# A two-layer graph network on one core: first norm applied with the output, bias as a matrix product, heads summed by one reduction, queries stored once and split at each visit

## The edit

- The first norm is no longer written over x. The layer keeps twice its reciprocal spread (`twice_rstd`), and the output stage multiplies x by it as it adds; the mean is not taken off there, since the last norm takes it off. GpSimd's instructions for it, 37 in the first layer and 12 in the output stage, go.
- `bo` is no longer halved and added to x by GpSimd (49 instructions). It is kept as three bf16 parts in three rows of a tile of zeros, made in the setup by VectorE, and a bf16 product of 128x128 ones with that tile begins each output tile's sum.
- The heads' sum is one reduction over a strided view in place of two additions.
- The table of queries holds H float32 columns in place of a high and a low half of H each. The first layer copies them by ScalarE alone. In the edge stage ScalarE rounds a window's H columns, and VectorE then subtracts to make the low half, once per visit in the second quarter.

```diff
-    q_tab = nc.dram_tensor("q_tab", (NP, 2 * H), F32, kind="Internal").ap()
+    q_tab = nc.dram_tensor("q_tab", (NP, H), F32, kind="Internal").ap()
...
@@ setup, GpSimd and VectorE
-                    nc.gpsimd.tensor_scalar(bo_half[:], bo_rep[:], half_one[:], no_shift[:], ALU.mult, ALU.add).then_inc(half_ready, 1)
+                    for row in (0, 32, 64):
+                        then(nc.vector.tensor_copy(bo_piece[:], bo_rest[:]))
+                        nc.vector.tensor_copy(bo_parts[row:row + 1, :], bo_piece[row:row + 1, :])
+                        then(nc.vector.tensor_tensor(bo_rest[:], bo_rest[:], bo_piece[:], ALU.subtract))
...
@@ first layer, GpSimd
-                    nc.gpsimd.tensor_scalar(x_sb[:, u, :], x_sb[:, u, :], rstd[:, g, 0, i:i + 1], shift[:, g, 0, i:i + 1],
-                                            ALU.mult, ALU.add).then_inc(x1_ready, 1)
@@ first layer, ScalarE
-                    nc.scalar.copy(q_out[:, t % OUT, 0:H], q_ps[:, t % SLOTS, 0:H]).then_inc(q_high, 1)
+                    nc.scalar.copy(q_out[:, t % OUT, :], q_ps[:, t % SLOTS, 0:H]).then_inc(q_copied, 1)
@@ first layer, VectorE
-                        nc.vector.tensor_tensor(q_out[:, t % OUT, H:2 * H], q_ps[:, t % SLOTS, 0:H], q_out[:, t % OUT, 0:H], ALU.subtract).then_inc(q_low, 1)
...
-                            nc.vector.tensor_tensor(halved[:, t % 3, :], weighed[:, t % 3, 0:2 * DH], weighed[:, t % 3, 2 * DH:], ALU.add).then_inc(halved_ready, 1)
+                            nc.vector.tensor_reduce(mixed[:, t % 3, :], weighed[:, t % 3, :].rearrange("p (h d) -> p d h", h=HEADS), AX.X, ALU.add).then_inc(mixed_ready, 1)
...
-                            nc.vector.tensor_tensor(mixed[:, t % 3, :], halved[:, t % 3, 0:DH], halved[:, t % 3, DH:], ALU.add).then_inc(mixed_ready, 1)
...
-                    nc.vector.scalar_tensor_tensor(out=shift[:, g, :, 0:n], in0=mean_var[:, g, 0:n, 0].unsqueeze(1).broadcast_to([P, 2, n]), scalar=-1.0,
-                                                   in1=rstd[:, g, :, 0:n], op0=ALU.mult, op1=ALU.mult).then_inc(shift_ready, 1)
+                    nc.vector.scalar_tensor_tensor(out=shift[:, g, 0:n], in0=mean_var[:, g, 0:n, 0], scalar=-1.0,
+                                                   in1=rstd[:, g, 1, 0:n], op0=ALU.mult, op1=ALU.mult).then_inc(shift_ready, 1)
+                    nc.vector.tensor_scalar(twice_rstd[:, STARTS[g]:STARTS[g] + n], rstd[:, g, 0, 0:n], 2.0, None, ALU.mult)
...
@@ edge stage, ScalarE and VectorE
-                    nc.scalar.copy(q_win[:], q_next[:]).then_inc(q_ready, 1)
+                    nc.scalar.copy(q_win[:, 0:H], q_next[:]).then_inc(q_high_ready, 1)
...
+                def low_queries():
+                    dve.wait_ge(q_high_ready, visit.cur)
+                    nc.vector.tensor_tensor(q_win[:, H:2 * H], q_next[:], q_win[:, 0:H], ALU.subtract).then_inc(q_ready, 1)
...
                                 one_hot(c)
+                                if c == 1:
+                                    low_queries()
                                 dot_rows(c, 0)
...
@@ output stage, GpSimd
-                for t in range(BIASED):
-                    nc.gpsimd.tensor_scalar(x_sb[:, t, :], x_sb[:, t, :], early_norm[:, 0, t:t + 1], early_norm[:, 1, t:t + 1],
-                                            ALU.mult, ALU.add).then_inc(x1_ready, 1)
...
-                    nc.gpsimd.tensor_tensor(x_sb[:, t, :], x_sb[:, t, :], bo_half[:], ALU.add).then_inc(rest_ready, 1)
@@ output stage, TensorE and VectorE
+                    nc.tensor.matmul(out_ps[:, t % SLOTS, 0:H], ones_bf[:], bo_parts[:], start=True, stop=False)
                     for k in range(2):
                         last = nc.tensor.matmul(out_ps[:, t % SLOTS, 0:H], sums_t[:, t % SLOTS, k * P:(k + 1) * P], wo[:, k, :],
-                                                start=(k == 0), stop=(k == 1))
+                                                start=False, stop=(k == 1))
...
-                    dve.wait_ge(rest_ready, t + 1)
-                    nc.vector.scalar_tensor_tensor(out=x_sb[:, t, :], in0=x_sb[:, t, :], scalar=2.0, in1=out_ps[:, t % SLOTS, 0:H],
+                    nc.vector.scalar_tensor_tensor(out=x_sb[:, t, :], in0=x_sb[:, t, :], scalar=twice_rstd[:, t:t + 1], in1=out_ps[:, t % SLOTS, 0:H],
                                                    op0=ALU.mult, op1=ALU.add).then_inc(sum_ready, 1)
```

More of the change, by code:

```diff
@@ L33 @@
 EPS = 1e-5
-BIASED = 12
 SLOPE = 0.01
@@ L75, in gnn_kernel @@
         wo = keep("wo", [P, 2, H], F32)
-        bo_rep = keep("bo_rep", [P, H], F32)
-        bo_half = keep("bo_half", [P, H], F32)
+        bo_parts = keep("bo_parts", [P, H], BF16)
+        ones_bf = keep("ones_bf", [P, P], BF16)
         dst_f = keep("dst_f", [P, BLOCKS * BLOCK_TILES], F32)
@@ L81, in gnn_kernel @@
         score_idx = keep("score_idx", [P, TILES], I32)
-        early_norm = keep("early_norm", [P, 2, BIASED], F32)
+        twice_rstd = keep("twice_rstd", [P, TILES], F32)
         x_parts = [range(a, min(a + 5, TILES)) for a in range(0, TILES, 5)]
@@ L142, in gnn_kernel @@
             half_pi = sb("half_pi", [P, 1], F32)
-            half_one = sb("half_one", [P, 1], F32)
-            no_shift = sb("no_shift", [P, 1], F32)
+            bo_rest = sb("bo_rest", [P, H], F32)
+            bo_piece = sb("bo_piece", [P, H], BF16)
             wd_raw = sb("wd_raw", [P, 2 * H], F32)
@@ L180, in _ @@
                     sp.wait_ge(zero_ready, 1)
-                    sp.dma_start(q_tab[TILES * P:NP, :], zeros[:]).then_inc(zeroed, 16)
+                    sp.dma_start(q_tab[TILES * P:NP, :], zeros[:, 0:H]).then_inc(zeroed, 16)
                     for i, first in enumerate(PAIRS):
@@ L209, in _ @@
                         nc.gpsimd.memset(x_t[:, :, N:TILES * P], 0.0).then_inc(pad_zero, 1)
+                    nc.gpsimd.memset(ones_bf[:], 1.0)
                     nc.gpsimd.memset(ident_bf[:], 0.0).then_inc(ident_zero, 1)
@@ L223, in _ @@
                     pool.dma_start(wo[:], wo_t.rearrange("(k p) n -> p k n", p=P)).then_inc(small_landed, 16)
-                    pool.dma_start(bo_rep[:], bo.partition_broadcast(P)).then_inc(small_landed, 16)
+                    pool.dma_start(bo_rest[:], bo.partition_broadcast(P)).then_inc(small_landed, 16)
                     pool.wait_ge(ends_ready, 2)
@@ L298, in _ @@
                     nc.vector.memset(half_pi[:], math.pi / 2)
-                    nc.vector.memset(half_one[:], 0.5)
-                    nc.vector.memset(no_shift[:], 0.0)
+                    nc.vector.memset(bo_parts[:], 0.0)
                     nc.vector.memset(bd_raw[:], 0.0).then_inc(bd_zero, 1)
@@ L394, in gnn_kernel @@
         output_stage(nc, dict(
-            x_sb=x_sb, ident=ident, wo=wo, bo_half=bo_half, early_norm=early_norm, sum_tab=sum_tab, out=out, N=N))
+            x_sb=x_sb, ident=ident, wo=wo, bo_parts=bo_parts, ones_bf=ones_bf, twice_rstd=twice_rstd, sum_tab=sum_tab, out=out, N=N))
 class Scope:
@@ L417, in layer0 @@
 def layer0(nc, shared):
-    x_sb, ident, wqkv, first_idx, score_idx, early_norm = (shared[n] for n in ("x_sb", "ident", "wqkv", "first_idx", "score_idx", "early_norm"))
+    x_sb, ident, wqkv, first_idx, score_idx, twice_rstd = (shared[n] for n in ("x_sb", "ident", "wqkv", "first_idx", "score_idx", "twice_rstd"))
     x_parts, x_landed, load_x, X_FIRST, N = (shared[n] for n in ("x_parts", "x_landed", "load_x", "X_FIRST", "N"))
@@ L453, in layer0 @@
         weighed = sb("weighed", [P, 3, H], F32)
-        halved = sb("halved", [P, 3, 2 * DH], F32)
         mixed = sb("mixed", [P, 3, DH], F32)
@@ L463, in layer0 @@
         rstd = sb("rstd", [P, CHUNKS, 2, C], F32)
-        shift = sb("shift", [P, CHUNKS, 2, C], F32)
+        shift = sb("shift", [P, CHUNKS, C], F32)
         normed = sb("normed", [P, RING, H], F32)
         normed_t = sb("normed_t", [P, SLOTS, 2 * P], F32)
-        q_out = sb("q_out", [P, OUT, 2 * H], F32R)
+        q_out = sb("q_out", [P, OUT, H], F32)
         kv_out = sb("kv_out", [P, OUT, 2 * H], F32)
@@ L477, in layer0 @@
             sem(n) for n in ("scored", "leaked", "topped", "centred", "exped", "totalled", "inverted", "alpha_ready"))
-        weighed_ready, halved_ready, mixed_ready, sum_ready, x1_ready, normed_ready = (
-            sem(n) for n in ("weighed", "halved", "mixed", "sum", "x1", "normed_ready"))
+        weighed_ready, mixed_ready, sum_ready, normed_ready = (
+            sem(n) for n in ("weighed", "mixed", "sum", "normed_ready"))
         stat_ready, var_ready, padded, first_inverse, unit_ready, unit_padded, unit_inverted, inverse_ready, rstd_ready, shift_ready = (
@@ L482, in layer0 @@
                              "rstd_ready", "shift_ready"))
-        turned, turned_copied, q_done, kv_done, q_high, q_low, kv_copied = (
-            sem(n) for n in ("turned", "turned_copied", "q_done", "kv_done", "q_high", "q_low", "kv_copied"))
+        turned, turned_copied, q_done, kv_done, q_copied, kv_copied = (
```

(80 more changed lines are left out.)

13 lines of the change are left out of this document (2 added, 11 removed).

## What the kernel has to compute

```python
def layernorm(x): return (x - mean(x)) / sqrt(var(x) + 1e-5)

# layer 0: N = 6250 nodes, 256 columns = 4 heads x 64
xt = x @ weight                                     # (N, 4, 64)
alpha = softmax(leaky_relu(xt[src]·attn_l + xt[dst]·attn_r), over the heads)
tmp[n] = sum over heads of alpha[n, h] * xt[dst[n], h]      # only the first N edges
x = layernorm(x + tmp repeated for the 4 heads)

# layer 1: 200,000 edges sorted by dst
xn = layernorm(x) * ln_g + ln_b
q, k, v = xn @ Wq.T + bq, xn @ Wk.T + bk, xn @ Wv.T + bv
dk, dv = silu(edge_attr @ Wdk.T + bdk), silu(edge_attr @ Wdv.T + bdv)
attn = silu(sum(q[dst] * k[src] * dk, axis=1)) * cosine_cutoff(edge_weight)
agg = segment_sum(v[src] * dv * attn[:, None], dst)
out = layernorm(x + agg @ Wo.T + bo)
```

## Where the time went without the edit

| | |
|---|---|
| time, median of 3 runs | 2395.04 us (2394.91 to 2400.24) |
| profiled execution, its own time | 2398.85 us |
| its span in the trace | 2397.1 us, mean granted TensorE clock 0.983 |
| TensorE busy | 2205.9 us, 92% |
| VectorE busy | 2134.9 us, 89% |
| ScalarE busy | 1928.1 us, 80% |
| GpSimd busy | 1718.6 us, 72% |
| moved by DMA | 642.53 MB, 268 GB/s |
| TensorE, VectorE busy from 180 to 240 us (first layer) | 54.07, 46.71 of 60 us |
| TensorE, VectorE busy from 2160 to 2220 us (edge stage) | 57.58, 56.56 of 60 us |
| TensorE, VectorE busy from 2340 to 2397 us (output stage) | 43.47, 41.24 of 57 us |

### Its profile

One profiled execution on the slowest core, in us unless ns is written; L12 is line 12 of the kernel. 1 busy time (PEld: TensorE's weight loads), 2 busy tenths in 40 slices (PEclk: granted clock), 3 DMA queues, 4 the chain that ended last, 5 costly groups with the idle time before them and its releaser, 6 DMA issues. The chain is left out here.

```text
span 2397.1 us, 50680 instructions
## 1 busy us (share of the span) xinstructions
PE 2205.9 (92%) x12012; PEld 1806.3 (75%) x12012; DVE 2134.9 (89%) x6170; ACT 1928.1 (80%) x4051; POOL 1718.6 (72%) x1791
## 2 busy tenths in 40 slices
PE   7489799999999999999999999999999999999987
PEld 6255578887777787787777787777877788778766
DVE  5577599999999999999999999999999999999967
ACT  3466588888888888888888888888888888888856
POOL 1675477777777777777777777777777777777763
PEclk9799899999999999999999999999999999999998
DMA  7687799999999999999999999999999999999963
GB/s 277 170 229 265 250 276 285 278 281 274 279 279 279 283 279 281 276 276 278 277 280 278 282 280 281 278 277 280 277 278 282 279 280 281 281 275 280 277 204 121
DMA packets 300662, 642.53 MB, mean 268 GB/s; under 512 B 63260, under 2 KB 120976, under 8 KB 300632
## 3 DMA queue, kind: packets, MB, share of 16 engines
q0 software_dynamic: 129840, 418.70, 59.5%
q1 hardware_dynamic: 168888, 217.10, 30.0%
q10 hardware_dynamic: 1904, 6.40, 0.7%
HBM read 583.36 MB, written 58.64 MB: 268 GB/s over the span
## 5 line engine op out<-in xcount | busy, mean ns | idle before, releaser
L980 POOL DMA_INDIRECT e_kv<-kv_tab,e_idx x1568 | 1542.4, 984 | 490.7 <-issue 427.8
L1109 ACT ACTIVATE e_gate_ps<-e_gate_ps 128x1024 f32<-128x1024 f32 x786 | 765.4, 1002 | 256.7 <-PE e_gate_ps L1041 256.6
L1181 DVE TENSOR_TENSOR e_gated<-e_kv,e_gate_ps 128x1024 f32<-128x1024 f32 x788 | 932.4, 1211 | 38.9 <-issue 31.8
L1028 PE MATMUL e_sum_ps<-e_gated,weighed_hot 128*128 128x256 f32 x3168 | 749.1, 379 | 2.1 <-ACT weighed_hot L1125 2.1
L1040 PE MATMUL e_gate_ps<-wd_hi_lo,high 128*128 128x512 f32 x1572 | 639.0, 406 | 105.1 <-DVE e_gated L1181 105.1
L1028 PEld LDWEIGHTS e_sum_ps<-e_gated,weighed_hot 128*128 128x128 f32 x3168 | 600.1, 190 | 98.4 <-ACT weighed_hot L1125 2.7
L1041 PE MATMUL e_gate_ps<-wd_bias,low 128*128 128x512 f32 x1572 | 619.9, 394 | 0.0
L1190 DVE CUSTOM_DVE_ANT_0 e_gated<-e_gated,e_q_ps 128x256 f32<-128x256 f32 x1576 | 572.0, 410 | 0.7 <-PE e_q_ps L1060 0.7
L1125 ACT ACTIVATE weighed_hot<-hot,e_attn 128x128 f32<-128x128 bf16 x1580 | 520.8, 402 | 42.3 <-DVE e_attn L1200 32.8
L1040 PEld LDWEIGHTS e_gate_ps<-wd_hi_lo,high 128*128 128x128 f32 x1572 | 295.8, 188 | 237.0 <-DVE e_gated L1181 103.2
L1059 PE MATMUL e_q_ps<-q_win,hot_t 128*128 128x256 f32 x1572 | 423.4, 303 | 0.6 <-DVE e_dot L1190 0.6
(11 more groups left out here) (160 smaller groups left out, 1394.9 us busy)
## 6 DMA issues: line engine op xcount, KB each, us to landing
e_attr<-attr_groups_dram SPq DMA_DIRECT2D x784, 128.0 KB
e_q_next<-q_tab SPq DMA_DIRECT2D x98, 256.0 KB
e_kv<-kv_tab,e_idx POOLq DMA_INDIRECT x1568
sum_tab<-e_sums SPq DMA_DIRECT2D x100, 128.0 KB
e_prior<-sum_tab SPq DMA_DIRECT2D x99, 128.0 KB
kv_tab<-l_kv_out SPq DMA_DIRECT2D x49, 256.0 KB, 3.7
q_tab<-l_q_out SPq DMA_DIRECT2D x49, 256.0 KB, 3.0
sum_tab<-zeros SPq DMA_DIRECT2D x25, 256.0 KB, 3.1
```

The costliest lines, as they stand in the source:

```text
L980: pool.indirect_dma_start(kv[:, k, :], None, kv_tab, bass.IndirectOffsetOnAxis(ap=idx[:, at:at + 1], axis=0)).then_inc(kv_landed[k // G][k ...
L1028: last = nc.tensor.matmul(sum_ps[:, 0:H], weighed_hot[:, c % 2, k, :], gated[:, c * G + k, H:2 * H], start=(c == 0 and k == 0), stop=(c == ...
L1109: nc.scalar.activation(gate_ps[:, 2 * p:2 * p + 2, :], gate_ps[:, 2 * p:2 * p + 2, :], ACT.Silu).then_inc(silu_ready[s][p], 1)
L1181: nc.vector.tensor_tensor(gated[:, pair(s, p), :], kv[:, pair(s, p), :], gate_ps[:, 2 * p:2 * p + 2, :], ALU.mult).then_inc(gated_ready[s] ...
```

## Forecast, written ahead of the run

The edge stage, some 2,040 of 2,397 us, was taken as bounded by VectorE and TensorE waiting on each other; 2395 + 23 (edge) - 6 (first layer) + 5 (output) + 1 (setup) = 2418 us, predicted 2417, range 2398 to 2434.

## Timing with the edit

The edit cost 0.7% of the run time.

The changed kernel takes 2412.84 us (median of 8 runs, 2409.85 to 2415.04) against 2395.1 us before: a ratio of 1.007, 95% interval 1.0059 to 1.0081, 17.7 us slower.

A forecast was written before the change was run, and what follows sets the result against it.

The forecast's parts named there:

- The size in the edge stage: Edge stage: of the new VectorE subtraction's 0.34 us, 0.23 us delays each visit, 23 us over 98 visits.
- the 0.11 us: Edge stage, last quarter: the part of the 0.34 us subtraction hidden by slack before TensorE's first gate product.
- That VectorE's idle time would not help: Edge stage: VectorE idles 0.71 us a visit before the segment sums, yet 0.23 us of the subtraction still delays the visit.
- The strongest way to the other side: Edge stage: subtraction vanishes in VectorE's 0.71 us idle time, and the first layer gives back 12 us; then 2389 us.
- That the halved load of the queries, ScalarE's shorter copy and 128 KB less a visit shorten nothing: Edge stage: these three savings shorten nothing that is waited for, so no time was counted for them.
- The first layer: First layer: without VectorE's wait for low halves and with one reduction, norms come earlier, 6 us less, mostly while filling.
- The output stage: Output stage: one more bf16 product per tile on TensorE adds 5 us over 49; GpSimd's work there was not waited for.
- The setup: Setup: some small added VectorE steps cost 1 us.
- The total: Whole kernel: 2417 us predicted, with 0.83 for slower by over 0.3%, 0.10 within 0.3%, 0.07 faster.

## Review

### Why the prediction came out as it did

**The main cause.** The change makes the kernel slower because VectorE's new subtraction of the queries' low half is made in each of 98 visits, at a place from where nearly all of it reaches the visit's end. With that subtraction alone left out the kernel took 2378.9 us in place of 2412.8, and its edge stage 2045.3 us in place of 2076.7: 31.4 us, 0.32 us a visit, of an instruction that holds VectorE for 0.34 us. The rest of the change, by itself, makes the kernel faster: 0.9936 of the time before.

**The size in the edge stage: mechanism right, one term missing.** The prediction took 0.34 us for the subtraction, let TensorE hide 0.11 us of it by the slack ahead of the third gate product of the last quarter, and got 0.23 us a visit, 23 us. The trace agrees on the first two: the slack between the one-hot's start and that product went from 0.26 to 0.14 us, so 0.12 us was hidden. But the 0.11 us was worked out with two errors that cancel. It counted the 0.26 us from the start of VectorE's next instruction, while the gated rows end 0.08 us later (0.18 us ahead of the product), and it took 0.15 us for the shortest step from gated rows to a product, which is 0.06 us here. What it missed is what a wait costs TensorE beyond its length. A product whose weights could not be loaded ahead took 0.50 us in place of 0.40, and the next of its kind started 0.56 us later in place of 0.46. Before, a product of 0.50 us stood only at the visit's start; now there is one in each of the last two quarters as well, and it is the last quarter's that delays the sums. 0.34 - 0.12 + 0.10 = 0.32 us, times 98 is 31.4 us. Between the two traces the stage grew by 29.2 us, some 2 us less, as VectorE's idle stretch behind the loop's branch (below) is 0.02 us shorter after the change.

**That VectorE's idle time would not help: right, and shown.** The strongest way to the other side was that the subtraction vanishes in the 0.71 us for which VectorE idles before it takes the sums. It did not; with the subtraction in, that idle time was still 0.70 us. The idle time takes work only if the work stands in front of it with nothing behind it that TensorE wants before the sums. Of two kernels without the low half, the one with a subtraction of the same size directly ahead of the sums took 2363.8 us and the one without it 2363.4 us, and the idle time was 0.41 us in place of 0.70. The real subtraction stands in the second quarter, before the gatings of two more quarters, and pushes them.

**That the halved load of the queries, ScalarE's shorter copy and 128 KB less a visit shorten nothing: right.** With the subtraction out and those three in, the edge stage was 2045.3 us against 2048.6 before; the stretch behind the loop's branch (below) was 0.30 us in place of 0.32, which accounts for 2 of these 3 us.

**The first layer: right in direction, too small.** Expected were 6 us, measured 10.8 (180.4 to 169.6 us). The prediction read that VectorE stood 28.9 us waiting to take the queries' low halves, but put little of it on the path, since TensorE was busy for 54 of 60 us. With these subtractions alone put back, the layer grew by 8.7 us (167.8 to 176.5). They held up the mixing behind them in VectorE's queue, and so the norms: the idle time of TensorE's weight loads and products until normed rows came, added up, was 84.6 us before, 72.5 us after the change and 82.5 us with the subtractions put back. How much is the waiting for ScalarE's copies (27.7 us) and how much the subtractions themselves (20.3 us of VectorE) was not shown. The remaining 2 us are no more than the same layer differs by between kernels with the same code (169.6, 167.8 and 167.7 us); the heads' reduction and GpSimd's 37 norms were not taken apart. The reduction is no gain in VectorE's time by itself: 588 ns against 287 + 229 for the two additions.

**The output stage: wrong.** The prediction had 5 us more for one bf16 product a tile and said that GpSimd's work there was not waited for. The first half holds in the trace: a tile's turn on TensorE went from 1.08 to 1.19 us, 0.11 us, and 49 of them are 5.4 us. That it fits is in part luck, as the price was half the duration of a product of 128 columns, and the new one has 256. The second half failed. GpSimd's adds of half the bias had stopped VectorE's computation of the shift, 6 columns that take 0.17 us, for 8.36 us, until GpSimd's run of additions ended. ScalarE stood 8.40 us for the shift, and TensorE 7.96 us for ScalarE. No list of waits named GpSimd, since the profile counts the stopped instruction as busy; its mean of 1098 ns for 6 columns was in the groups. Behind the stop TensorE's granted clock was 0.50 in place of 1.00 (1.2 GHz and not 2.4), so that the next three tiles took 5.80 us (2343.67 to 2349.47) in place of 3 x 1.08, 2.5 us more. Without GpSimd's adds the stage went from 82.3 to 78.2 us in spite of the added product: 5.4 us more for the product, 8.0 us less for the stop and 2.5 us less for the slow clock behind it make 5.1 us less, and the 1 us by which the measured 4.1 us falls short of that was not taken apart. With 49 additions on spare data that nobody waits for put into the changed kernel, the shift took 22.6 us, the stage 25.1 us more and the kernel 2435.9 us. The Trainium skill has this in "SBUF — State Buffer", section "SBUF: two separate sides": VectorE and GpSimd share a port pair by an exclusive lock, and a VectorE operation with two SBUF inputs and a GpSimd operation that reads SBUF block one another for the length of an instruction. The trace agrees on who stops whom; on the length the measurement decides: the stop lasted for the whole run of back-to-back additions, not for one of 0.7 us.

**The setup**, in which VectorE gets some small steps more: right, 0.8 us for 1.

The total, 2417 us predicted against 2412.8, is closer than its terms: the edge stage was 6 us too small, the first layer 5 us and the output stage 9 us too slow. That these largely cancel is luck.

**What no term had: where the loop stands.** VectorE's idle stretch behind the edge loop's branch is 0.30 us a visit in the changed kernel, and it depends on how many instructions stand ahead of the loop in VectorE's program. With 92 memsets added ahead of it, in time that VectorE had to wait anyway, the stretch was 0.20 us and the kernel took 2401.4 us, 11 us less, of which 8.4 us lie in the edge stage. In the kernel without the low half, two memsets ahead of the loop took it from 2378.9 to 2363.4 us. The traces also hold VectorE's control instructions: from the loop's branch to the load of a register behind it (`walk`, the number of visits of the next window) the median was 0.50 us in the changed kernel and 0.41 with the 92 memsets, 0.40 us without the low half and 0.29 with the two memsets as well, with no wait in between. So what the position changes is the time in which VectorE passes through its own control instructions; why is open. The Trainium skill says in "Runtime: NRT & Kernel Launch", section "Instruction fetch mechanics", that a taken branch to a target outside the two pages of instructions then held has to wait for the target's page to be fetched; no run here shows fetches, and the stretches of 0.30, 0.20 and under 0.1 us were only seen, not derived.

The kernel before and the changed one both have the long stretch (0.32 and 0.30 us), so this accounts for about 2 us, in the changed kernel's favour. But it hid a cause once: with the low halves put back in the first layer, the whole kernel was no slower (2409.4 us), because its edge loop had moved to a better place.

### What to carry to other kernels

In a loop whose engines pass work around in a ring, idle time of an engine is worth something only at the place where it lies: ask of a new instruction what stands behind it before that wait. What it then costs is its length, less the free time ahead of the consumer's next step, plus what the consumer loses by having to wait, here 0.10 us for TensorE.

A GpSimd stream that nobody waits for can still stop VectorE; look for a VectorE instruction whose time is far over that of its like (here 8.36 us against 0.17), not for a wait.

Judge an edit that adds or takes away instructions ahead of a loop by its stages, and try the same loop at another position before a difference of under 1% is put down to the edit.

### What the runs showed that was not expected

- Two memsets ahead of VectorE's loop changed a kernel by 15.5 us (2378.9 to 2363.4 us), 0.16 us for each of 98 visits; 92 memsets changed another by 11 us, 8.4 us of it in the 98 visits.
- One VectorE instruction on 6 columns was stopped for 22.6 us by a run of 49 GpSimd additions, each of which took 0.68 us on average (33.45 us for all).
- A TensorE product of 512 columns behind a wait for its weights took 0.50 us in place of 0.40.
- A stop of 8.36 us on VectorE went on in TensorE's clock: behind it the granted clock was 0.50 in place of 1.00, and four products took 1.91 us in place of 1.03.
